# Last scan steps of a four-layer kernel: the first shared chunk's residual, mean and normalization are placed inside half 1's last two steps, with part of the sums on GpSimd

### What is the reference?

```python
    def _L1_conv_ref(feature, conv_w, conv_b, prelu_a):
        Wc = conv_w[:, :, 0, 4]
        def step(prev, x_i):
            y = jnp.einsum('oc,nch->noh', Wc, prev) + conv_b[None, :, None]
            y = jnp.where(y >= 0, y, prelu_a * y)
            cur = y + x_i
            return (cur, cur)
        x = jnp.moveaxis(feature, 3, 0)
        _, fwd_rest = jax.lax.scan(step, x[0], x[1:])
        fl = jnp.concatenate([x[0:1], fwd_rest], axis=0)
        _, bwd_rest = jax.lax.scan(step, fl[-1], fl[:-1], reverse=True)
...
    def _ln_t(v, eps=1e-05):
        m = jnp.mean(v, axis=-1, keepdims=True)
        s = jnp.var(v, axis=-1, keepdims=True)
        return (v - m) / jnp.sqrt(s + eps)
...
    x = x + _L1_conv_ref(_ln_c(x), ...)
    t = _to_tokens(x)
    t = t + _L1_ffn_ref(_ln_t(t), ...)      # router, experts, and
        # shared = silu(xt @ shared_w_gate) * (xt @ shared_w_up) @ shared_w_down
```

### What was edited?

GpSimd adds the residual to columns 1 to 6 of chunk 0 as soon as half 0's step 10 has left column 1, in two operations, and totals them in two more. VectorE adds and totals column 0 after half 0's last step, whose result is no longer split. Chunk 0's mean is a matmul inside half 1's step 10, its centring stands inside VectorE's part of the same step, its squares and the copy of the residual follow on ScalarE, and the rest stands inside step 11: the totals of the squares on VectorE, variance and spread between TensorE's output tiles, and the scaling and both splits ahead of VectorE's own columns of that step. The last weight piece is split one turn earlier. Chunk 0's first product starts with the high part alone, and the mean of chunk 1 stands inside it; chunk 2's residual stands ahead of chunk 1's centring. `curh` and `curl` become separate tiles for each half.

```diff
-        with eng.Fori(0, turn - LEAD) as s:
+        with eng.Fori(0, turn - LEAD - 1) as s:
             n = 2 * turn + LEAD
             step(1, s + turn, s * -1 + (turn - 1), s * 2 + n)
             step(0, s + (turn + LEAD), s * -1 + (turn - 1 - LEAD), s * 2 + (n + 1))
             between(2, s)
+        between(3, 0)
+        step(1, STEPS - LEAD - 1, LEAD, 2 * STEPS - LEAD - 2)
+        step(0, STEPS - 1, 0, 2 * STEPS - LEAD - 1)
+        after(0)
         for i in range(STEPS - LEAD, STEPS):
             step(1, i, STEPS - 1 - i, STEPS + i)
-            after(i - (STEPS - LEAD))
-
+            after(i - (STEPS - LEAD) + 1)
...
+                if half == 1 and isinstance(i, int) and i == STEPS - 2 and o == 2:
+
+                    pe.wait_ge(prelu_neg, (2 * STEPS - LEAD) * CT)
+                    pe.wait_ge(first_totalled, 1)
+                    ln_mean(pe, ND0, DBANK)
+                if half == 1 and isinstance(i, int) and i == STEPS - 1 and o == 1:
+                    ln_var(pe, ND0, DBANK)
+                if half == 1 and isinstance(i, int) and i == STEPS - 1 and o == 2:
+                    ln_spread(pe, ND0, DBANK)
...
-        def after(i):
-            if i == 1:
-                ln_mean(pe, ND0, DBANK)
-
         pe.wait_ge(wc_split, 2)
-        scan_steps(pe, step, begin, after)
-        ln_var(pe, ND0, DBANK)
-        ln_spread(pe, ND0, DBANK)
+        scan_steps(pe, step, begin, lambda i: None)
...
+                if half == 1 and isinstance(i, int) and i == STEPS - 1 and o == 0:
+                    ln_std(act, ND0, 0, DBANK)
...
+                keep_residual(act, 0, 0, 16)
 
         scan_steps(act, step, begin, after)
-        ln_std(act, ND0, 0, DBANK)
...
+        pool_eng.wait_ge(cur_ready[0], STEPS)
+        later = [view(S, a * TOK + HN, [TOK, 2], [HN, W - 1], [1, CN]) for a in (0, 2)]
+        for a in (0, 2):
+            nc.gpsimd.tensor_tensor(later[a // 2], view(X, a * TOK + 1, [TOK, 2], [1, W - 1], [W, CN]), later[a // 2], ALU.add
+                                    ).then_inc(later_summed, 1)
         pool_eng.wait_ge(shared_split, 2 * NSW)
-        pool_eng.wait_ge(xc_ready, 1)
-        ln_pool_columns(pool_eng, ND0, 0)
+        pool_eng.wait_ge(var_ready, ND0 + 1)
+        pool_eng.wait_ge(later_summed, 2)
+        nc.gpsimd.tensor_tensor(view(SQ, CN, [TC, 2], [CN, W - 1], [1, CN]), later[0], later[1], ALU.add).then_inc(halved, 1)
+        pool_eng.wait_ge(halved, ND0 * 2 + 1)
+        nc.gpsimd.tensor_tensor(SQ[:, 0, CN:TC], SQ[:, 0, CN:TC], SQ[:, 1, CN:TC], ALU.add).then_inc(totalled, 1)
...
+                if half == 1:
+                    normalize_first()
                 next_column(0)
-                centre_columns(dve, ND0, 0, DBANK)
-                chunk_0()
                 next_column(1)
-                dve.wait_ge(scan_next, n * PAIRS + PAIRS)
-                dve.sem_inc(cur_ready[half], 1)
                 return
             m = n * 2 + (1 if isinstance(n, int) and n == 0 else 2)
+            if half == 1 and isinstance(i, int) and i == STEPS - 2:
+                m = m - 2
             next_column(0)
             dve.wait_ge(scan_sum[half], i * CT + CT)
             dve.wait_ge(scan_next, n * PAIRS + 1)
             scan_parts(dve, m, half, w, 0, 2)
             if isinstance(n, int) and n == 0:
                 ln_centre(dve, N_LAST, xchunk(NCH - 1), LBANK)
+            if half == 1 and isinstance(i, int) and i == STEPS - 2:
+                centre_columns(dve, ND0, 0, DBANK)
...
+            elif part == 2:
+                shared_piece(s + 8, s + 2)
             else:
-                shared_piece(s + 8, s + 2)
+                shared_piece(NSW - 1, NSW // 2 - 1)
...
+                first = view(S, 0, [TOK, CT], [1, CN])
                 dve.wait_ge(scan_next, (2 * STEPS - LEAD) * PAIRS)
-                residual_sum(dve, 0)
+                dve.wait_ge(shared_split, 2 * NSW)
+                nc.vector.tensor_tensor(first, view(X, 0, [TOK, CT], [W, CN]), first, ALU.add).then_inc(xc_ready, 1)
                 dve.wait_ge(xc_ready, 1)
-
-        def chunk_0():
+                nc.vector.tensor_tensor(SQ[:, 0:2, 0:CN], view(S, 0, [TOK, 2], [1, CN]), view(S, 2 * TOK, [TOK, 2], [1, CN]),
+                                        ALU.add).then_inc(first_halved, 1)
+                dve.wait_ge(first_halved, 1)
+                nc.vector.tensor_tensor(SQ[:, 0, 0:CN], SQ[:, 0, 0:CN], SQ[:, 1, 0:CN], ALU.add).then_inc(first_totalled, 1)
+
+        def normalize_first():
+            dve.wait_ge(squared, ND0 + 1)
+            nc.vector.tensor_tensor(SQ[:, 0:2, :], SQ[:, 0:2, :], SQ[:, 2:4, :], ALU.add).then_inc(halved, 1)
+            dve.wait_ge(halved, ND0 * 2 + 2)
+            nc.vector.tensor_tensor(SQ[:, 0, :], SQ[:, 0, :], SQ[:, 1, :], ALU.add).then_inc(sq_totalled, 1)
             residual_tiles(1, 0, 2)
-            dve.wait_ge(sq_totalled, ND0 + 1)
+            ln_rstd(dve, ND0)
...
             residual_tiles(1, 2, CT).then_inc(xc_ready, 1)
-            ln_rstd(dve, ND0)
             ln_apply(dve, ND0, D[:], DBANK)
             split_hi(dve, 0)
             split_lo(dve, 0)
...
+        def pair_first(fs, b, vh, vl):
+
+            for last in range(2):
+                pe.wait_ge(d_split, 1 + last)
+                for k, t0 in enumerate((0, CT)):
+                    for t in range(CT):
+                        for j, (w, v) in enumerate(((swh, vl),) if last else ((swh, vh), (swl, vh))):
+                            mm = nc.tensor.matmul(banks[b + k][:, 0:TC], w[:, t0 + t, fs], v(t), start=not last and t == 0 and j == 0,
+                                                  stop=last == 1 and t == CT - 1)
+                if not last:
+                    ln_mean(pe, ND0 + 1)
+            mm.then_inc(s_pair, 1)
...
-            if ahead:
+            if ahead and not first:
                 ln_mean(pe, c + (ND0 + 1))
             vh, vl = xparts(c)
-            pe.wait_ge(d_split, c * 2 + 2)
+            if not first:
+                pe.wait_ge(d_split, c * 2 + 2)
...
+                    if first:
+                        pe.wait_ge(prelu_neg, 2 * STEPS * CT)
...
+                if first and f == 0:
+                    pair_first(fs, b, vh, vl)
...
-        pe.wait_ge(prelu_neg, 2 * STEPS * CT)
...
+            first = isinstance(c, int) and c == 0
+            if first:
+                residual_sum(dve, c + 2)
             if ahead:
                 dve.wait_ge(xc_ready, c + 2)
                 centre_columns(dve, n, c + 1)
-            if not isinstance(c, int) or c + 2 < NCH:
+            if not isinstance(c, int) or 0 < c < NCH - 2:
                 residual_sum(dve, c + 2)
             hidden(c, 0)
```

More of the change, by code:

```diff
@@ L187, in metaformer_kernel @@
     wcl = at("wcl", oW + 16384, [P, CT, C], F32R)
-    curh = at("curh", oW, [P, 2, CT, HN], F32R)
-    curl = at("curl", oW + 24576, [P, 2, CT, HN], F32R)
+    curh, curl = [[at(f"{name}{half}", oW + 24576 * half + 4 * CT * HN * i, [P, CT, HN], F32R) for half in range(2)]
+                  for i, name in enumerate(("curh", "curl"))]
     pos = at("pos", oW + 31744, [P, 2, CT, HN], F32)
@@ L1351, in scan_steps @@
             between(2, s)
+        between(3, 0)
+        step(1, STEPS - LEAD - 1, LEAD, 2 * STEPS - LEAD - 2)
+        step(0, STEPS - 1, 0, 2 * STEPS - LEAD - 1)
+        after(0)
         for i in range(STEPS - LEAD, STEPS):
             step(1, i, STEPS - 1 - i, STEPS + i)
-            after(i - (STEPS - LEAD))
+            after(i - (STEPS - LEAD) + 1)
+    later_summed, first_halved, first_totalled = sem("later_summed"), sem("first_halved"), sem("first_totalled")
     N_LAST = 3 * NCH - 1
@@ L1370, in scan_parts @@
         cur = view(S, a * TOK + half * HALF + w * HN, [TOK, b - a], [1, HN])
-        copy(curh[:, half, a:b, :], cur).then_inc(scan_hi, 1)
+        copy(curh[half][:, a:b, :], cur).then_inc(scan_hi, 1)
         dve.wait_ge(scan_hi, m + 1)
-        return nc.vector.tensor_tensor(curl[:, half, a:b, :], cur, curh[:, half, a:b, :].bitcast(F32), ALU.subtract)
+        return nc.vector.tensor_tensor(curl[half][:, a:b, :], cur, curh[half][:, a:b, :].bitcast(F32), ALU.subtract)
     def scan_tensor(pe):
@@ L1383, in step @@
                     for k, (w, v) in enumerate(((wch, curh), (wch, curl), (wcl, curh))):
-                        mm = nc.tensor.matmul(dst, w[:, ct, o * P:(o + 1) * P], v[:, half, ct, :],
+                        mm = nc.tensor.matmul(dst, w[:, ct, o * P:(o + 1) * P], v[half][:, ct, :],
                                               start=ct == 0 and k == 0, stop=ct == CT - 1 and k == 2)
@@ L1391, in begin, with keep_residual @@
                 ln_var(pe, N_LAST, LBANK)
-        def after(i):
-            if i == 1:
-                ln_mean(pe, ND0, DBANK)
         pe.wait_ge(wc_split, 2)
-        scan_steps(pe, step, begin, after)
-        ln_var(pe, ND0, DBANK)
-        ln_spread(pe, ND0, DBANK)
+        scan_steps(pe, step, begin, lambda i: None)
```

(17 more changed lines are left out.)

### What did one profiled run look like?

The page is one execution under the profiler, slowest core; times in us unless marked ns, Lnnn a source line. Parts: engine busy times, 40 slices in busy tenths (PEclk is TensorE's granted clock), DMA queues, the critical chain, the costliest instruction groups (busy, mean ns, idle before and its releaser), DMA issues.

```text
span 1737.0 us, 25180 instructions
## 1 busy us (share of the span) xinstructions
PE 1594.7 (92%) x9050; PEld 1526.3 (88%) x9050; DVE 1213.6 (70%) x1753; ACT 465.7 (27%) x712; POOL 302.8 (17%) x183
## 2 busy tenths in 40 slices
PE   3957758899999999899879999999999999999997
PEld 3755647799999999899869999999999999999997
DVE  6989898588777787699879998544544465554454
ACT  2233122333333334255443434111111111111110
POOL 4545344212222222100022212000000000000000
PEclk9957575899999999899989999999999999999998
DMA  7443230000000000010001000120100014444216
GB/s 176 107 94 113 56 105 23 23 1 1 0 0 0 0 0 25 1 54 20 0 0 38 20 36 20 46 77 24 47 25 24 24 61 62 61 43 67 98 17 58
DMA packets 110791, 71.60 MB, mean 41 GB/s; under 512 B 74212, under 2 KB 102806, under 8 KB 110486
## 3 DMA queue, kind: packets, MB, share of 16 engines
q1 hardware_dynamic: 105943, 70.87, 18.1%
q10 hardware_dynamic: 4800, 0.09, 0.2%
HBM read 56.70 MB, written 16.19 MB: 42 GB/s over the span
## 4 chain that ended last, share of the span: by engine, by line
PE 83%; DVE 10%; issue 3%; ACT 1%; POOL 1%; DMA 0%; SPq 0%; ACTq 0%; DVEq 0%; POOLq 0%
PE bank L1566 42%; PE bank L1203 9%; PE bank L1213 9%; PE bank L1384 7%; PE bank L1657 4%; PE bank L806 3%; PE bank L769 2%; PE bank L278 1%; PE bank L790 1%; PE bank L312 1%; DVE S L346 1%; DVE SQ L338 1%; DVE XN L324 1%; DVE gate L1014 1%; DVE HL L1276 1%
## 5 line engine op out<-in xcount | busy, mean ns | idle before, releaser
L1566 PE MATMUL bank<-xhi,kwh 128*128 (+1 forms) x1024 | 350.0, 342 | 0.3 <-DVEq L2021 0.3
L1566 PE MATMUL bank<-xlo,kwh 128*128 (+1 forms) x1024 | 349.3, 341 | 0.0
L1566 PE MATMUL bank<-xhi,kwl 128*128 (+1 forms) x1024 | 349.0, 341 | 0.0
L1964 DVE TENSOR_TENSOR prod<-sgk,bank 128x392 f32<-128x392 f32 x128 | 71.9, 562 | 271.6 <-ACT sgk L1947 271.6
L1947 ACT ACTIVATE sgk<-bank 128x392 f32<-128x392 f32 x128 | 63.7, 498 | 530.8 <-PE bank L1921 274.6
L1566 PEld LDWEIGHTS bank<-xhi,kwh 128*128 128x128 f32 x1024 | 192.6, 188 | 0.7 <-issue 0.7
L1566 PEld LDWEIGHTS bank<-xlo,kwh 128*128 128x128 f32 x1024 | 192.4, 188 | 0.0
L1566 PEld LDWEIGHTS bank<-xhi,kwl 128*128 128x128 f32 x1024 | 192.2, 188 | 0.0
L1213 PE MATMUL bank<-HH,wq 128*128 128x392 f32 x512 | 183.5, 358 | 0.6 <-DVE HL L1276 0.6
L1203 PE MATMUL bank<-XH,wq 128*128 128x392 f32 x512 | 173.0, 346 | 3.9 <-DVE XH L1024 3.9
L1203 PE MATMUL bank<-XL,wq 128*128 128x392 f32 x512 | 172.6, 345 | 0.9 <-DVE XL L1026 0.8
(11 more groups left out here) (217 smaller groups left out, 3224.8 us busy)
## 6 DMA issues: line engine op xcount, KB each, us to landing
cwraw<-in_L_conv_conv_w SPq DMA_DIRECT2D x16, 576.0 KB, 3.9
kraw<-in_L_ffn_w_gate SPq DMA_DIRECT2D x16, 512.0 KB, 3.6
kraw<-in_L_ffn_w_up SPq DMA_DIRECT2D x16, 512.0 KB, 4.6
y_d<-XC SPq DMA_DIRECT2D x8, 784.0 KB, 3.9
fin<-y_d SPq DMA_DIRECT2D x8, 784.0 KB, 9.4
out<-fin SPq DMA_DIRECT2D x32, 196.0 KB, 8.2
X<-in_x SPq DMA_DIRECT2D x12, 392.0 KB, 6.4
raw<-in_L_ffn_up_kernel SPq DMA_DIRECT2D x8, 512.0 KB, 5.6
```

Source lines behind the costliest of these rows:

```text
L1566: mm = nc.tensor.matmul(dst, w(t), v(t), start=t == 0 and k == 0, stop=t == n - 1 and k == 2)
L1964: nc.vector.tensor_tensor(prod[:, f, :], sgk[:, f, :], banks[2 + f][:, 0:TC], ALU.mult).then_inc(k_prod, 1)
```

### How long did it take before?

| | before |
|---|---|
| median of 3 executions | 1741.02 us (1737.65 to 1741.09) |
| profiled execution | 1738.89 us, span 1737.0 us |
| TensorE matmuls busy | 1594.7 us (92%) |
| VectorE busy | 1213.6 us (70%) |
| ScalarE busy | 465.7 us (27%) |
| GpSimd busy | 302.8 us (17%) |
| mean granted TensorE clock | 0.936 |
| matmuls of the scan (L1384) | 717.5 to 870.1 us |

### What happened to the run time?

The changed kernel takes 1743.11 us (median of 15 executions, 1737.78 to 1744.21), the kernel before 1740.02 us (median of 15, 1736.65 to 1741.46). The profiled execution took 1743.11 us, its span is 1740.1 us.

A forecast was written before the change was run, and what follows sets the result against it. The prediction took one serial chain through all engines, not TensorE's rate, to bound the kernel where the change acts. Its terms, 15.9 - 6.2 - 2.4 + 2.3 - 3.7 = 5.9 us saved, gave 1735 us, range 1729 to 1742.

The forecast's parts named there:

- the 3.5 us counted for GpSimd: Last scan steps: GpSimd's four operations, about 5.6 us together, and VectorE shut each other out, costing 3.5 us.
- the third step: Tail to chunk 0's down product: TensorE waits 3.7 us for chunk 1's variance; 2.3 us return from the clock.
- The first step of the sum: Ahead of half 1's last scan step: centring, the mean's wait and GpSimd's operations start it about 6.2 us later.
- the 2.7 us that the sum had for the rest: Same late start without GpSimd's share: centring 1.79 us, mean's wait 1.4 us, omitted splits against the moved weight piece.
- its case for a slower kernel: Last scan steps and chunk 1's variance: GpSimd holds VectorE up, TensorE's clock falls, 1744 us; slower had chance 0.12.
- The second step: Last scan step to first product: 15.9 us chain mostly hidden; deviation, spread, first split reach past by 2.4 us.

### Why was the prediction wrong?

The forecast was 1735 us, 5.9 us less, all of it in the stretch from the end of the scan to the down product of the first shared chunk. This stretch, counted here from VectorE's last instruction on half 0's step 10, grew by 2.4 us instead (66.02 for 63.66), and the kernel by about 3 us (ratio 1.0017, 1.0009 to 1.0025). The mechanisms named were the right ones, but two steps of the sum failed: the 3.5 us counted for GpSimd, which cost 6.6 us at the start of the last scan step, and the low clock of TensorE behind its waits, for which the sum had nothing on the cost side.

**Main cause: GpSimd's early operations.** They hold VectorE up where it sets the pace of the scan. Added to the kernel before, they made it slower by 0.31% (0.19 to 0.44, 1747.92 against 1741.87 us). Left out of the changed kernel (whose chunk 0 then lacks that residual and total), that kernel was faster than the kernel before, ratio 0.9963 (0.9949 to 0.9977), and the stretch fell from 66.02 to 59.20 us. So they turn a gain of 4.5 us there into a loss of 2.4. They are not the whole of the miss: without them the forecast sum would have been 9.4 us saved, and the run without them saved 4.5. Of the other 4.9 us, 3.4 lie in the tail, the third step below (27.36 us in that run, 22.59 before, 1.4 more forecast).

**The first step of the sum** had the last scan step start 6.2 us later. It started 9.7 us later (27.11 us into the stretch for 17.40). Without GpSimd's operations it started 3.1 us later (20.47), close to the 2.7 us that the sum had for the rest. With them it was 6.6 us more, where 3.5 were counted. Of these, the lengthened instructions of VectorE are 5.2 us; the other 1.4 us are put down to the clock, the next point. The share was about right: 3.5 of 5.6 us of GpSimd's work by the forecast, 5.2 of 7.7 us by the trace, and VectorE had been busy for 18.7 of the 20 us from 830 to 850 in the kernel before. What was mis-sized is how long the four operations last: 4.65 + 1.92 + 1.16 = 7.7 us, not 5.6. The two sums, which read one input with a step of seven elements, took 2.32 us each for 672 elements, and the total over contiguous runs took 1.92 us for the same number. How much of the 7.7 us is the step and how much is GpSimd's own waiting for VectorE stays open: a total of 784 contiguous elements took 1.87 us in the kernel before.

The Trainium skill, SBUF — State Buffer, "Who interferes with whom", says of the port pair that both engines use that in VectorE's faster two-port modes whoever comes first holds it for the whole instruction, and that VectorE instructions with two SBUF inputs meet GpSimd's reads too. The trace agrees: a weight subtraction took 2.36 us beside GpSimd's sum and 0.69 us after it, and a cast 2.28 against 0.42. The Trainium skill, GPSIMD Engine Reference, "Performance pitfalls for Q7 kernels", has reads with a step over 8 bytes slower; here the step is 28 bytes, and 2.32 against 1.92 us is in that direction, though no run here separates it from the waiting.

**A term that was missing from the sum: the clock ahead of the last step.** The delay left TensorE idle for 5.98 us before half 1's step 10. At the low level of its clock the next 24 matmuls took 5.46 us; without GpSimd's operations the idle time was 0.81 us and the same 24 took 2.95 us, 2.5 us less. The prediction named this only in its case for a slower kernel, whose 1744 us came within 1 us of the measurement. In the kernel before with GpSimd's operations added, TensorE was idle for 4.81 us ahead of the same step, and there the last step started only as much later as the lengthened instructions came to (5.20 for 5.19 us). VectorE had no idle time there from 857 to 868 us, as it still split half 0's last result, which the change leaves out; so the slower matmuls were hidden behind it.

**The second step**, the last scan step and what follows it up to the first product, was to take 10.2 us instead of 23.7. It took 12.7. The overlap itself worked: 0.11 us lie between the last scan matmul and the first product, where 15.9 us lay before. But TensorE, not the chain of normalization, set the end of it: idle for 5.26 us before the step, it ran the step's first 12 matmuls in 2.90 us, about 0.24 us each, where 24 at the full clock took 2.69, or 0.11 each. The 48 matmuls that took 7.77 us before lasted 12.7 us with the variance and the spread inside; these two took about 2.9 us of TensorE, and the other 2 us are matmuls at the low clock. There was a slow start before, too, after 5.05 us of idle time, but the clock was back sooner. This is a clock cost that the sum had left out; no run tried it by itself.

**The third step**, the tail, was to give back 1.4 us net: 3.7 us of waiting for chunk 1's variance less 2.3 us from the warm start of chunk 0. It gave back 3.6 us (26.23 for 22.59). The wait was shorter than forecast, 1.84 us, and the warm start came true: 24 matmuls and chunk 1's mean took 5.0 us together, where 24 alone took 6.71 before. But after that wait the clock was low again, where it had been full up to 897 us: the variance matmul took 1.64 us instead of 0.66 and the next 48 took 10.55 instead of 8.84. With chunk 2's residual put later, the wait went and the down product came 5.2 us earlier, so the wait and the clock behind it were the reason; yet 3.9 us of that came back, as a wait of 2.05 us for a hidden tile and the slow matmuls behind it. The Trainium skill, TensorE: Matmul & The Clock Gate, "HAM oscillation — how this bites in real kernels", describes a kernel whose matmuls start cold again after each of its waits; the rows here agree, with 5.46 us for 24 matmuls after 5.98 us of idle time against 2.95 us after 0.81.

Added up: 3.5 us more in the first step, 2.5 in the second, 2.2 in the third are 8.2 us, the distance from -5.9 to +2.4. GpSimd's share, 6.8 us of the whole stretch by leaving its operations out, is larger than the first step's miss, because 3.5 us for it were in the sum already. How the change does with this residual and its totals on another engine was not tried. The whole kernel differs by 3 us and the stretch by 2.4, which is within the interval of the ratio; from the end of the stretch to the last down matmul, at 1127 us, the two traces stay 2.0 us apart.

### What carries over to other kernels?

Work given to GpSimd is not free for VectorE: read from the trace how many microseconds VectorE is really idle in the place chosen, and where it is hardly idle count most of GpSimd's duration as delay of VectorE (5.2 of 7.7 us here). Take that duration from an operation of the same shape and strides, not scaled from a contiguous one. When a serial tail is spread between matmuls, count each new wait of TensorE twice, once as idle time and once as the matmuls behind it at the low clock, unless another engine sets the pace there and hides them. Filling one long gap can open others (here 5.98 and 1.84 us), each with a slow start of its own.

### What did the runs show of the hardware?

A wait of only 1.84 us, ahead of the variance of the second shared chunk, was followed by slow matmuls: 10.55 us for 48 that took 8.84 before. With that wait removed (the residual of the third chunk put later) the variance matmul took 0.82 us instead of 1.64. The waits of 5.05, 5.26 and 5.98 us ahead of scan steps were all followed by slow ones, and one of 0.81 us was not, or hardly (24 in 2.95 us, against 2.69 at full clock). The granted clock of the stretches below shows where the changed kernel ran slowly (the columns are the stretch and its length, busy time and count of TensorE, its weight loads, VectorE, ScalarE and GpSimd, granted clock, DMA share, GB/s), first of the changed kernel, then of the kernel before:

```profile
857.50:863.00 5.50, 5.48 (x25) 5.48 (x26) 3.46 (x7) 0.79 (x2) 0.00 (x0) 0.50 0.00 0
863.00:866.00 3.00, 3.00 (x24) 2.72 (x24) 1.31 (x2) 1.57 (x4) 0.00 (x0) 1.00 0.00 0
871.00:885.00 14.00, 13.35 (x68) 13.35 (x69) 9.99 (x10) 5.75 (x10) 2.87 (x2) 0.55 0.00 0
885.00:897.00 12.00, 10.22 (x56) 9.26 (x54) 8.26 (x9) 4.80 (x7) 2.86 (x2) 1.00 0.01 1
897.00:911.00 14.00, 13.94 (x61) 12.78 (x62) 9.55 (x13) 7.95 (x8) 2.97 (x3) 0.76 0.01 2
```

```profile
871.00:885.00 14.00, 5.16 (x18) 3.69 (x18) 8.44 (x7) 4.57 (x3) 5.70 (x4) 0.60 0.00 0
...
897.00:911.00 14.00, 14.00 (x81) 13.40 (x80) 11.71 (x13) 9.24 (x9) 2.91 (x2) 1.00 0.01 1
```

The first 24 matmuls behind the 5.98 us of idle time ran at a granted clock of 0.50, the low level (1.2 of 2.4 GHz), and the next 24 at 1.00. From 871 to 885 us TensorE was granted 0.55, the low level for most of that time, with 68 matmuls in it; before, 0.60 was granted there too, but only 18 matmuls ran at it. From 885 to 897, the 1.84 us wait included, it was 1.00, and from 897 to 911 it was 0.76, for 1.00 in the kernel before; 61 matmuls were started for 81.
